# Unread matmuls in TensorE's waits: norms at the layer seams and ahead of the barriers

**Profiler page.** One profiled execution on the slowest core, in us unless ns is written; L12 is line 12 of the kernel. 1 busy time (PEld: TensorE's weight loads), 2 busy tenths in 40 slices (PEclk: granted clock), 3 DMA queues, 4 the chain that ended last, 5 costly groups with the idle time before them and its releaser, 6 DMA issues. The chain is left out here.

```text
span 685.7 us, 6790 instructions; the slowest of 8 cores (679.0 to 685.7 us)
## 1 busy us (share of the span) xinstructions
PE 562.9 (82%) x1745; PEld 264.0 (38%) x1756; DVE 499.5 (73%) x989; ACT 336.0 (49%) x709; POOL 274.6 (40%) x263
## 2 busy tenths in 40 slices
PE   4878788888979877789999989994878887878766
PEld 2335343334444433344444434332462233333322
DVE  3898796667767975447777452967747879998996
ACT  1436688564567985322231213552306865744530
POOL 0462244425944554000000001430011589997994
PEclk9998697789985989859999997997767779998998
DMA  8940002221232123130221000000030234362230
GB/s 244 350 168 0 1 13 43 54 47 31 40 63 46 39 48 70 55 124 0 94 89 49 0 0 1 0 0 1 0 122 2 64 61 123 64 129 54 66 57 15
DMA packets 43270, 41.64 MB, mean 61 GB/s; under 512 B 35776, under 2 KB 36032, under 8 KB 42592
## 3 DMA queue, kind: packets, MB, share of 16 engines
q1 hardware_dynamic: 43232, 41.21, 22.8%
HBM read 32.48 MB, written 0.33 MB: 48 GB/s over the span
## 5 line engine op out<-in xcount | busy, mean ns | idle before, releaser
L2168 DVE TENSOR_TENSOR_SCAN s_ss_st<-s_ss_da,s_banks 128x512 f32<-128x512 f32 x64 | 74.6, 1208 | 1.1
L541 POOL TENSOR_SCALAR s_exps<-s_exps,s_inv 128x512 bf16<-128x512 bf16 x64 | 45.2, 714 | 61.9 <-DVE s_inv L611 61.9
L853 POOL TENSOR_TENSOR s_loc_work<-s_loc_work,s_loc_tot 128x384 f32<-128x384 f32 x32 | 27.9, 873 | 49.6 <-DVE s_loc_tot L987 49.6
L594 DVE TENSOR_SCALAR_CACHE_REDUCE s_scores<-s_att_s 128x512 bf16<-128x512 f32 x64 | 43.5, 680 | 5.7 <-PE s_att_s L486 5.6
L2211 POOL TENSOR_TENSOR s_ss_hc<-s_ss_st,s_ss_cs 128x512 f32<-128x512 f32 x32 | 40.5, 1266 | 12.4 <-DVE s_ss_st L2168 9.7
L2314 PE MATMUL s_banks<-s_hid,s_experts 128*128 128x512 f32 x64 | 33.8, 655 | 12.7 <-DVE s_norm_cen L2379 12.7
L268 POOL TENSOR_TENSOR s_sc_n_rstd<-s_sc_n_var,held_pack 128x4 f32<-128x4 f32 x3 | 3.0, 1007 | 101.6 <-DVE s_sc_n_var L262 101.6
L517 ACT ACTIVATE s_exps<-s_scores 128x512 bf16<-128x512 bf16 x64 | 39.8, 622 | 6.7 <-DVE s_scores L597 6.5
L1387 DVE TENSOR_TENSOR s_hid<-s_gate,s_u_ps 128x512 f32<-128x512 f32 x32 | 22.0, 686 | 25.1 <-PE s_u_ps L1306 22.2
L527 ACT ACTIVATE s_junk_act<-s_exps 128x512 bf16<-128x512 bf16 x64 | 39.5, 618 | 0.1
L2216 POOL TENSOR_TENSOR s_ss_hc<-s_ss_st,s_ss_cs 128x512 f32<-128x512 f32 x31 | 39.4, 1270 | 0.0
(11 more groups left out here) (453 smaller groups left out, 1358.6 us busy)
## 6 DMA issues: line engine op xcount, KB each, us to landing
s_ss_cs<-held_c SPq DMA_DIRECT2D x32, 256.0 KB, 4.1
s_experts<-in_moe SPq DMA_DIRECT2D x8, 768.0 KB, 4.2
held_pack<-in_pack SPq DMA_DIRECT2D x1, 4947.5 KB, 39.9
s_experts<-in_moe SPq DMA_DIRECT2D x8, 512.0 KB, 6.7
held_pack_early<-in_pack_early SPq DMA_DIRECT2D x1, 3050.0 KB, 26.1
held_pack_early<-in_pack_early SPq DMA_DIRECT2D x1, 1357.0 KB, 9.2
held_packb<-in_packb SPq DMA_DIRECT2D x1, 1320.2 KB, 13.8
held_pack_early<-in_pack_early SPq DMA_DIRECT2D x1, 1024.0 KB, 17.3
```

What stands on the lines that cost most here:

```text
L541: pool.tensor_scalar(row, row, self.stat(self.inv, u), 1.0, ALU.mult, ALU.mult).then_inc(self.scaled, 1)
L594: dve.tensor_scalar(row, self.s_ps[u % 2][:, :], 1.0, MASKED, ALU.mult, ALU.max, accum_out=top).then_inc(self.s_copied, 1)
L2168: dve.tensor_tensor_scan(self.st[:, r, c, way], self.da[:, u % self.DEEP, c, way], self.dbu[:, c, way], 0.0, ALU.mult, ALU.add).then_inc(s ...
```

**Timings so far.**

| | before |
|---|---|
| median of 3 runs | 686.5 us (683.52 to 687.57) |
| the profiled execution's own time | 687.48 us |
| its span, slowest core | 685.7 us |
| spans of the 8 cores | 679.0 to 685.7 us |
| mean granted TensorE clock of the cores | 0.864 to 0.877 |
| TensorE busy | 562.9 us, 82% |
| VectorE busy | 499.5 us, 73% |
| ScalarE busy | 336.0 us, 49% |
| GpSimd busy | 274.6 us, 40% |
| first norm of layers 1, 2, 3 begins at | 286.4, 412.1, 499.0 us |

**Computes.**

```python
xn = _layernorm(x);  x = x + attention0(xn) + local_layers0(xn)      # layer 0 (bf16 and f32)
xn = _layernorm(x);  x = x + spectral_conv(xn) + soft_mixture(xn)    # layer 1
xn = _layernorm(x);  x = x + gated_memory(xn) + fp4_mlp(xn)          # layer 2, its memory has an rms norm inside
xn = _layernorm(x);  x = x + state_space(xn) + top1_mixture(xn)      # layer 3, its state space has a second norm

def _layernorm(x, axis=-1, eps=1e-05):
    m = jnp.mean(x, axis=axis, keepdims=True)
    v = jnp.var(x, axis=axis, keepdims=True)
    return (x - m) / jnp.sqrt(v + eps)
```

**Change tried.** A helper issues n products of 128x128 by 128x512 in bf16 into a PSUM bank that nobody reads at that time. It is called in the input norm (3, 5, 3 and 8 products), in the first norms of layers 1, 2 and 3 and the second one of layer 3 (2 ahead of the variance, 2 ahead of the spread, 3 after it), in the gated memory's norm (8, 6, 4), and 8 times at the end of TensorE's program in layers 0, 1 and 2, ahead of the barrier.

```diff
+def fill(k, pe, bank, n, src=None):
+    src = k.xnb if src is None else src
+    for _ in range(n):
+        pe.matmul(bank, src[:, 0:P], src[:, :], start=True, stop=True)
...
 class Norm:
     def __init__(self, k, s, tag, src, dst, bank, after=None, gain=None, bias=None, centred=True, eps="eps",
-                 buffers=None, bank2=None):
+                 buffers=None, bank2=None, spare=None, fills=(2, 2, 3)):
+        self.spare, self.fills = spare, fills
...
+    def tensor_fill(self, pe, i):
+        if self.spare is not None:
+            fill(self.k, pe, self.spare, self.fills[i])
+
     def tensor_var(self, pe):
+        self.tensor_fill(pe, 0)
         for p, bank in enumerate(self.banks):
             pe.wait_ge(self.sq_ready, p + 1)
...
     def tensor_spread(self, pe):
+        self.tensor_fill(pe, 1)
         for p, bank in enumerate(self.banks):
             pe.wait_ge(self.rstd_ready, p + 1)
...
             ins.then_inc(self.spread_ready, 1)
+        self.tensor_fill(pe, 2)
...
 class InputNorm:
     def tensor(self, pe):
         w, var = self.k.w, self.var_ps
+        spare, xb = self.spare_ps[:, :], self.k.xb
+        pe.wait_ge(self.k.x_loaded, 16)
+        fill(self.k, pe, spare, 3, xb)
         self.k.need(pe, "norm")
         pe.wait_ge(self.x_ready, 1)
         pe.matmul(self.mean_ps[:, :], w("mean"), self.xf, start=True, stop=True).then_inc(self.mean_ready, 1)
+        fill(self.k, pe, spare, 5, xb)
         pe.wait_ge(self.sq_ready, 1)
...
         ins.then_inc(self.var_ready, 1)
+        fill(self.k, pe, spare, 3, xb)
         pe.wait_ge(self.rstd_ready, 1)
...
         ins.then_inc(self.spread_ready, 1)
+        fill(self.k, pe, spare, 8, xb)
         pe.wait_ge(self.ready, 1)
...
 # layer 0
                 share((chained(layer.tensor(pe) for layer in layers), LocalLayer.COSTS * DEPTH), (att.tensor(pe), Attention.COSTS))
+                fill(k, pe, att.s_ps[0][:, :], 8)
 # layer 1
+        norm.spare = conv.bank2
...
                 take_turns((conv.tensor(pe), 1, .5), (mix.tensor(pe), 2, .5), (prep.tensor(pe), 1, 2))
+                fill(k, pe, conv.bank2, 8)
 # the gated memory of layer 2
         self.norm = Norm(k, s, "gm_norm", self.y[:, :], k.h[:, :], self.k_ps, (self.y_out, 1), centred=False, eps="rms_eps",
-                         bank2=self.y_ps)
+                         bank2=self.y_ps, spare=self.q_ps, fills=(8, 6, 4))
 # layer 2
-        norm = Norm(k, s, "main", k.x[:, :], k.xn[:, :], banks[0], bank2=banks[1])
+        norm = Norm(k, s, "main", k.x[:, :], k.xn[:, :], banks[0], bank2=banks[1], spare=banks[4])
...
                 share((mem.tensor(pe), GatedMemory.COSTS), (mlp.tensor(pe), Fp4Mlp.COSTS))
+                fill(k, pe, mem.k_ps, 8)
 # layer 3, the state space's norm and the first norm
-                         buffers=norm_buffers, bank2=banks[1])
+                         buffers=norm_buffers, bank2=banks[1], spare=banks[4])
...
-        norm = Norm(k, s, "main", k.x[:, :], k.xn[:, :], banks[0], buffers=buffers, bank2=banks[1])
+        norm = Norm(k, s, "main", k.x[:, :], k.xn[:, :], banks[0], buffers=buffers, bank2=banks[1], spare=banks[4])
```

More of the change, by code:

```diff
@@ L322, in __init__ @@
         self.rstd = s.sb("in_rstd", [P, NT])
-        self.mean_ps, self.var_ps = att.s_ps[0], att.s_ps[1]
+        self.mean_ps, self.var_ps, self.spare_ps = att.s_ps[0], att.s_ps[1], att.o_ps
         (self.x_ready, self.mean_ready, self.sq_ready, self.var_ready, self.var_rounded, self.std_ready, self.rstd_ready,
```

**After the run.** Run time went down by 0.63%.

The kernel with the change takes 682.1 us (median), against 687.2 us in the runs beside it: a ratio of 0.9937, 95% interval 0.9924 to 0.9951, so 4.3 us faster (the medians themselves lie 5.1 us apart). In a few executions one die of the chip was disturbed, before and after alike; they stand in the medians of this document and are left out of every ratio.

The account below looks back on a forecast made before the run. It took the seams as bound by a short chain through all engines, with TensorE at 1.2 GHz. Norms 4 us, products behind them 2, 1.5 and 0.7, together 8; less costs, net 6: 681 us, from 674 to 688.

Parts of the forecast that it names:

- the sum: All seams: four norms 4 us, products behind them 2, 1.5 and 0.7 us, together 8 us; net 6 us after costs.
- The clock falls at the seams and the fills hold it: At the seams TensorE runs at 1.2 GHz; bf16 products in its waits may keep the clock up, spreads 146 ns less.
- I expect not every one to hold.: Across the seams: net gain is 6 us if the clock holds at all, and some were expected to fail.
- The sum for layer 3, 2 us for two norms and 1.5 us behind them: Layer 3: about 1.0 us saved in each norm, and 1.5 us in the products at 514 to 520 us.
- Layer 2: 1 us in the norm and 0.7 us behind it: Layer 2's first norm saves about 1.0 us, and the products behind it 0.7 us.
- The gated memory's norm gives almost nothing: In the gated memory's norm almost no gain, since VectorE is busy for 11.49 of 12 us.
- The eight fills put layer 2's barrier off by 0.9 us: At layer 2's end, eight fills of 0.21 us and more end near 499 us, so the barrier comes 0.9 us later.
- Layer 1: 1 us in the norm, 2 us in the products behind it: Layer 1's norm saves about 1.0 us; the products at 294 to 300 us save a third of 6 us, 2 us.
- The input norm's fills cost 0.5 us: In the input norm, still slow, fills that outlast their waits cost about 0.5 us.
- The lower of its two clock levels.: At the seams TensorE was said to stand at the lower of two clock levels, 1.2 GHz.

Follow-up runs that it names:

- the second trace: The whole change run again, unaltered, on the same chip as the run with zeros, against the kernel before: 685.2 us, ratio 0.9953.

**Why the prediction was right.**

It said 681 us, from 674 to 688, and 682.1 us was measured, with a ratio of 0.9937. The main cause of the gain is the one it named. TensorE's clock, which fell to 0.50 (1.2 GHz) at every seam, stands at 1.00 (2.4 GHz) there, and the short products of the norms and those right behind them take a third less and more: a spread product of layer 3's main norm 275 ns in place of 421 ns, the eight products behind layer 3's second norm 3.70 us in place of 6.01 us (core 7 of after, then core 2 of before):

```profile
511.62 3.70 PE L1971 MATMUL s_banks<-h,held_pack 128*128 128x512 f32 x8 [0.43 <-DVE h L298]
```

```profile
513.81 6.01 PE L1945 MATMUL s_banks<-h,held_pack 128*128 128x512 f32 x8 [0.96 <-DVE h L282]
```

On a core whose clock then stays up, layers 1, 2 and 3 are 1.1, 2.7 and 4.6 us shorter than the mean core's before. The kernel gains 4.3 us and not 8: many cores stood for long at a third level of the clock, 0.81, so that the mean of all core spans fell by 5.5 us only, and the slowest of eight cores, which sets the time, was one of them in both traces of the change. That the size came out near is luck, as two errors cancelled: the sum gave 6 us where a core whose clock stays up gained 8.4, and it had nothing for the 0.81 or for the slowest of eight cores, which took the difference and more back.

Point by point:

- **The clock falls at the seams and the fills hold it.** Right, and both kinds of fill are needed for a core's full gain. With the fills in the norms alone the kernel took 686.6 us (ratio 0.9984), with those ahead of the barriers alone 684.0 us (0.9954). In the first the clock was 0.50 from 0.6 to 7.4 us into layer 3, in the second from 2.3 to 19.4 us. In the kernel's time the second can't be told from the whole change; in layers 1 to 3 it is 2.2 us shorter in the mean of its cores, and the change 7.8 us.
- **"I expect not every one to hold."** This step failed. In both traces of the change no core was at 0.50 in the first 9 us of any of the three layers; a core was at 1.00 there, or at 0.81 if it had come to the seam so. The gain was cut elsewhere, by the 0.81.
- **The sum for layer 3, 2 us for two norms and 1.5 us behind them.** Too small. From the layer's first product to the first one behind its second norm it was 513.81 - 498.98 = 14.8 us and is 511.62 - 499.72 = 11.9 us; the eight products behind save 2.3 us more. The layer gains 4.6 us on a core with the clock up, the rest being given back further on.
- **Layer 2: 1 us in the norm and 0.7 us behind it.** Too small as well. Its norm gains 1.1 us, the products that follow 2.1 us: the gated memory's result stands 58.1 us after the layer's start before (core 2) and 54.9 us after it now (core 0). Before, the clock stayed at 0.50 to 11 or 12 us into this layer, so its first products behind the norm were slow too.
- **The gated memory's norm gives almost nothing.** Right. From that result to layer 3's first product it was 28.8 us and is 29.4 us, and the difference is the barrier's. VectorE is busy for 11.49 of 12 us there in both, and the 18 fills neither gain nor cost time that shows.
- **The eight fills put layer 2's barrier off by 0.9 us.** Right in kind: TensorE is done 0.90 us after VectorE, and the wait grew from 0.90 to 1.57 us, by 0.7 us. Ahead of layers 1 and 2 it grew by 0.1 and by nothing.
- **Layer 1: 1 us in the norm, 2 us in the products behind it.** This term failed. Layer 1 gains 0.9 us in the mean and 0.3 us against five of the eight cores before. The 2 us were sized from a window of core 2, one of three cores where the clock stayed at 0.50 to about 14 us into the layer; on the other five it was back at 1.00 after 11 us. The products do get faster, but behind them stands a softmax on VectorE, and TensorE now waits for it. Core 7 of after, then core 5 of before, the product on the softmax's result and the next f32 pair:

```profile
303.87 0.64 PE L1312 MATMUL s_y_ps<-held_pack,s_cw_parts 128*96 128x128 f32 x4 [2.30 <-DVE s_cw_parts L1392]
...
306.77 2.07 PE L1329 MATMUL s_u_ps<-s_weighted_x,s_experts 128*128 128x512 f32 x2 [0.78 <-DVE s_weighted_x L1403]
```

```profile
295.75 0.64 PE L1289 MATMUL s_y_ps<-held_pack,s_cw_parts 128*96 128x128 f32 x4 [0.97 <-DVE s_cw_parts L1369]
...
298.65 1.13 PE L1306 MATMUL s_u_ps<-s_weighted_x,s_experts 128*128 128x512 f32 x2 [0.78 <-DVE s_weighted_x L1380]
```

  After, the first of them comes 11.3 us into the layer (292.54 to 303.87), before 13.3 us (282.50 to 295.75): 1.9 us ahead. But TensorE idled 2.30 us for it in place of 0.97, the clock is at 0.50 from 3 us behind that wait, and the pair takes 2.07 us in place of 1.13. The first product of the convolution behind its norm, 17 us later, is only 0.3 us ahead (28.35 us into the layer on core 0 of after, against 28.66 on core 5 of before). The low clock was shortened, from 0.6 to 11 us and 18 to 21 us into the layer to 14 to 21 us, and not removed. The wait for the softmax, which has no fills, lies just ahead of it; fills in that wait were not tried.
- **The input norm's fills cost 0.5 us.** No cost was found: alone they gave 687.3 us, ratio 0.9993 (0.9972 to 1.0014). That interval is too wide to rule 0.5 us out.
- **"The lower of its two clock levels."** What the prediction left out is the third level, 0.81 of 2.4 GHz. On a core that stands at it from the end of layer 2 on, layer 3 lasts 185.5 us or more and not 182.3, and layer 2 85.5 us and not 84.3, so it gains 4 us and not 8. That holds within one execution too, where two cores of the chip had 680.3 and 674.8 us, 4.4 of these 5.5 us in layers 2 and 3. A few cores that never stood at 0.81 lost some time too: core 7 of the second trace took 1.2 us more in layer 1 and 1.5 us more in layer 3, where its clock was at 0.50 once more, from 10 to 13 us into the layer; why is open. In both traces of the change the cores that had stood at 0.81 are those with a mean clock under 0.885. Over the 19 executions of the change that count, the 80 core spans with such a clock average 678.6 us and the 72 others 674.2 us; none of the 19 has every core among the others, and in 17 the slowest core is one of the 80. The mean of all core spans fell by 5.5 us, from 682.0 us (25 executions of the kernel before, taken beside the experiments) to 676.5 us.

Is the 0.81 a price of the change? It isn't new, but in these traces it comes sooner. In the three without fills in the norms (before; input norm's fills alone; barriers' fills alone) it begins at 622 to 626 us, on two to four cores, and lasts to the end. In four of the five traces with such fills it begins at 479 to 487 us, in the last 13 us of layer 2, on two to four cores, and lasts, with falls to 0.50 between, to 641 to 649 us (with the norms' fills alone the other four cores had it from 625 to 627 us on). In the fifth, the first trace of the change, two cores had it from 558 us and two others from 9 to 257 us, through most of layer 0; these two ended layer 0 at 287.7 and 292.5 us, the other six by 286.7 us. So the 0.81 alone doesn't account for the 292.5 us of that trace's slowest core, and what does is open. Eight traces are few, and the kernel before may have long stretches too: in 10 of its 25 executions named above both cores of a pair show a mean clock under 0.86, below the 0.864 and 0.867 of the two cores that had 0.81 for 56 us in its trace. So that the change brings the 0.81 on is likely and not shown. Reading zeros in the fills didn't remove it (two cores still had it), so it doesn't need data in the fills; which fills or products bring it on was not tried, nor whether fewer would do.

**What to carry to other kernels.**

Where a chain of short products crosses a barrier and a norm, look at the granted clock from the last product ahead of the barrier to the first long run behind the norm. Here unread products held it through the norm only where they covered both the wait at the barrier and the waits in the norm: with one kind alone the mean core lost 0.6 or gained 2.2 us over layers 1 to 3, with both it gained 7.8. Then look at the next wait behind, since a clock held for 14 us can fall just there, as it did in layer 1, and price the eight fills of a barrier against the slack of the engine that ends the layer. On eight cores the gain of one core isn't the gain of the kernel: read every core's clock and span, for the slowest one may be at a level that the page of another never shows.

**What the runs showed of the hardware.**

- Beside 1.00 and 0.50 the clock stood at 0.81: for 56 us without a break on two cores of the kernel before, for some 160 us with falls to 0.50 between on four cores of the change run again. It was always on both cores of a pair (0 and 1, 2 and 3, 4 and 5, 6 and 7), on one to four pairs, and not on the same ones in the two traces of the change. 41 products took 19.10 us at it and as many 16.20 us at 1.00.
- The fills in the norms and those ahead of the barriers don't add up: over layers 1 to 3 the mean core was 0.6 us longer with the first alone, 2.2 us shorter with the second alone, and 7.8 us shorter with both.
- bf16 products of 128x128 by 128x512, eight in a row at 1.00, took 1.89 us together, with activations; one of them took 379 ns from issue to end, and with zeros the same.
